# Rows, statistics and router by sequence, routing on 128 partitions, latent attention in one program

**Trace summary.** One profiled execution on the slowest core, in us unless ns is written; L12 is line 12 of the kernel. 1 busy time (PEld: TensorE's weight loads), 2 busy tenths in 40 slices (PEclk: granted clock), 3 DMA queues, 4 the chain that ended last, 5 costly groups with the idle time before them and its releaser, 6 DMA issues. The chain is left out here.

```text
span 6031.6 us, 133507 instructions
## 1 busy us (share of the span) xinstructions
PE 5122.0 (85%) x49616; PEld 2615.2 (43%) x49616; DVE 3317.8 (55%) x6356; ACT 3776.5 (63%) x10667; POOL 2134.9 (35%) x1789
## 2 busy tenths in 40 slices
PE   7997999899998999899989999899973189889972
PEld 3223444444443444344444444344431045545562
DVE  4333666466655665566646665566656734434432
ACT  3786788578866877587857787588730045445520
POOL 0112454144424543244414443354400144343304
PEclk8998999999999999999999999899985589988996
DMA  0002333133313333133313332233300100000045
GB/s 21 1 1 89 105 114 123 36 111 108 111 54 99 113 101 99 59 111 108 112 42 108 109 108 79 77 113 108 113 4 1 34 1 2 2 3 1 1 133 48
DMA packets 265398, 416.30 MB, mean 69 GB/s; under 512 B 43602, under 2 KB 87657, under 8 KB 262784
## 3 DMA queue, kind: packets, MB, share of 16 engines
q1 hardware_dynamic: 259920, 399.82, 21.7%
q0 software_dynamic: 4784, 7.45, 1.4%
HBM read 53.12 MB, written 11.53 MB: 11 GB/s over the span
## 5 line engine op out<-in xcount | busy, mean ns | idle before, releaser
L963 ACT ACTIVATE pr<-banks,nm,rnl 128x96 f32<-128x96 f32 x3072 | 1276.0, 442 | 9.7 <-DVE nm L712 3.2
L838 POOL TENSOR_TENSOR pr<-pr,ri 128x768 f32<-128x768 f32 x384 | 564.2, 1469 | 1691.0 <-DVE ri L719 1677.1
L1031 PE MATMUL banks<-xs,wqkv 128*128 128x512 f32 x1536 | 877.9, 668 | 118.6 <-POOL xs L832 78.8
L707 DVE TENSOR_REDUCE banks<-banks 128x8 f32<-128x768 f32 x384 | 371.2, 967 | 662.3 <-PE banks L1098 661.6
L963 ACT ACTIVATION_READ_ACCUMULATOR pr<-banks,nm,rnl 128x1 f32 x3072 | 663.4, 216 | 0.0
L662 DVE TENSOR_TENSOR t<-banks,rot 128x512 f32<-128x512 f32 x768 | 520.2, 677 | 145.1 <-ACT sqs L934 145.0
L848 POOL TENSOR_TENSOR xq<-xcsd,t 128x512 f32<-128x512 f32 x384 | 489.5, 1275 | 156.4 <-DMA t<-t 155.6
L1130 PEld LDWEIGHTS banks<-pt,vb 96*64 96x64 f32 x12288 | 397.2, 140 | 304.4 <-DVE pt L725 201.3
L666 DVE TENSOR_TENSOR xcsd<-banks,rot 128x512 f32<-128x512 f32 x768 | 520.4, 678 | 0.0
L947 ACT ACTIVATE vst<-banks 128x512 f32<-128x512 f32 x384 | 229.3, 597 | 458.9 <-PE banks L1041 449.2
L1283 POOL TENSOR_TENSOR pr<-pr,ri 128x256 f32<-128x256 f32 (+3 forms) x256 | 320.2, 1253 | 515.9 <-DVE ri L1319 515.8
(11 more groups left out here) (306 smaller groups left out, 8554.5 us busy)
## 6 DMA issues: line engine op xcount, KB each, us to landing
t<-t SPq DMA_DIRECT2D x1536, 128.0 KB, 2.1
vb<-vst SPq DMA_DIRECT2D x192, 384.0 KB, 4.3
vb<-vst SPq DMA_DIRECT2D x192, 256.0 KB, 3.6
vb<-vst SPq DMA_DIRECT2D x96, 128.0 KB, 4.8
wqkv<-p_Wqkv SPq DMA_DIRECT2D x7, 1536.0 KB, 8.3
wup<-p_wup SPq DMA_DIRECT2D x16, 512.0 KB, 4.5
rot<-c_rot SPq DMA_DIRECT2D x7, 1024.0 KB, 7.5
vb<-vst SPq DMA_DIRECT2D x96, 64.0 KB, 3.8
```

What stands on the lines that cost most here:

```text
L707: dve.tensor_reduce(maxima.rearrange("p (l a) -> p l a", a=2), scored.rearrange("p a (l k) -> p l a k", k=KB), AX.X, ALU.max, negate=True)\
L838: pool.tensor_tensor(probs, probs, m.ri[:, i % 2, :].unsqueeze(2).to_broadcast([P, 2 * PH, KB]), ALU.mult).then_inc(s["norm"], 1)
L963: last = act.activation(m.pr[:, i % 2, pl, a, :], s_ps[:, a, pl * KB:(pl + 1) * KB], ACT.Exp, bias=m.nm[:, i % 2, 2 * pl + a:2 * pl + a + ...
L1031: pe.matmul(ring(g, n), m.wqkv[:, col:col + P], m.xs[:, g // 2 % 2, :], start=True, stop=True)\
```

**Old kernel.**

| | us |
|---|---|
| median of 3 runs | 6035.57 |
| profiled execution / its span | 6033.39 / 6031.6 |
| first copy of the rows starts | 4502.3 |
| statistics start | 4507.8 |
| router's first copy | 4551.4 |
| routing's first instruction (VectorE) | 4607.0 |
| routing's last instruction ends | 4782.8 |
| latent attention's first instruction (VectorE) | 4801.9 |
| first pass ends / second begins | 5271.2 / 5277.2 |
| second pass ends | 5755.8 |
| first gather of the last stage | 5927.1 |
| end of span | 6031.6 |

**Reference program.**

```python
xn = layernorm(x)                       # 4096 tokens x 128
x = x + attn1(xn) + moe(xn)
# attn1: latent attention, 16 heads of 64, causal, per sequence
lat = xn @ w_kv_down; k, v = split(lat @ w_kv_up); q = xn @ w_q
y = softmax(mask(q @ k.T / 8)) @ v;  y @ w_out
# moe: 32 experts, top 2, at most 160 tokens per expert
st = [mean, std, min, max, l2, share of |xn| < 1e-6]      # per token
probs = softmax(gelu([xn, st] @ r1.T + r1_b) @ r2.T)
routed = the two best experts of each token
idx = per expert, the 160 routed tokens of highest prob   # ties: earlier token first
out = sum over the experts of weight * expert(xn[idx])
```

**Patch.** It does four things. The stages of rows, statistics and router become one stage that works sequence by sequence: ScalarE copies the rows out of PSUM and sums the squares, VectorE reduces, GpSimd makes one comparison, and the standard deviation comes from the sum of squares. Routing keeps the four quarters of the tokens on 128 partitions (32 experts x 4) throughout; the four sorted lists are merged by maxima and a bitonic network, and TensorE adds up counts over the quarters. The loads of the latent attention's weights and the zeroing run inside the routing stage. The latent attention is one program of 8 sequences with no loop, and the indirect sends are issued one by one, each after a normalization in the second half of a sequence's steps. The ring of the last stage grows from 4 to 16 tiles.

```diff
-            pool.wait_ge(s["ids"], 1)
-            for t in range(LR * KT):
-                for j in range(2):
-                    pool.indirect_dma_start(d["s_in"], bass.IndirectOffsetOnAxis(ap=m.slotb[:, j, t:t + 1], axis=0),
-                                            m.xrb[:, t, :], None,
-                                            bounds_check=SLOTS - 1, oob_is_err=False).then_inc(s["sent"], 16)
-            for n in range(LR * NI):
+            def send(k):
+                t, j = divmod(k, 2)
+                pool.indirect_dma_start(d["s_in"], bass.IndirectOffsetOnAxis(ap=m.slotu[:, j, t:t + 1], axis=0),
+                                        m.xr[:, t, :], None,
+                                        bounds_check=SLOTS - 1, oob_is_err=False).then_inc(s["sent"], 16)
+            sends = 0
+            for n in range(B * NI):
                 normed(n)
-            pool.wait_ge(s["sent"], 16 * 2 * LR * KT)
+                if n % NI >= NI // 2 and sends < 2 * B * KT:
+                    send(sends)
+                    sends += 1
+            pool.wait_ge(s["sent"], 16 * 2 * B * KT)
...
+def rows_router(nc, m, d):
+    with stage(nc, "router", "w", "turned", "row", "sq", "under", "small", "mean", "most", "least", "few", "scaled",
...
+                act.wait_ge(s["turned"], c + 1)
+                act.activation(m.xr[:, here(c), :], tiles(c), ACT.Copy).then_inc(s["row"], 1)
+                act.wait_ge(s["row"], c + 1)
+                for t in range(KT):
+                    last = act.activation(m.sq2[:, t, :], m.xr[:, c * KT + t, :], ACT.Square,
+                                          accum_out=m.red[:, 0, c * KT + t:c * KT + t + 1])
+                last.then_inc(s["sq"], 1)
+            act.wait_ge(s["dev"], 1)
+            act.activation(m.stats[:, :, 4], m.red[:, 0, :], ACT.Sqrt, bias=m.zcol).then_inc(s["root"], 1)
+            act.activation(m.stats[:, :, 1], m.red[:, 1, :], ACT.Sqrt, bias=m.zcol).then_inc(s["root"], 1)
...
+            turn(0)
+            for c in range(B + 1):
+                if c + 1 < B:
+                    turn(c + 1)
+                if c < B:
+                    hidden(c)
+                if c:
+                    scored(c - 1)
...
+            def small(c):
+                dve.wait_ge(s["under"], c + 1)
+                dve.scalar_tensor_tensor(out=m.sqr[:, here(c), :], in0=m.xr[:, here(c), :], scalar=-1e-6,
+                                         in1=m.sqr[:, here(c), :], op0=ALU.is_gt, op1=ALU.mult).then_inc(s["small"], 1)
+            def few(c):
+                dve.wait_ge(s["small"], c + 1)
+                dve.tensor_reduce(stat(5, c), m.sqr[:, here(c), :], AX.X, ALU.add).then_inc(s["few"], 1)
             for c in range(B):
+                if c:
+                    small(c - 1)
+                dve.wait_ge(s["row"], c + 1)
+                dve.tensor_reduce(stat(0, c), m.xr[:, here(c), :], AX.X, ALU.add).then_inc(s["mean"], 1)
+                dve.tensor_reduce(stat(2, c), m.xr[:, here(c), :], AX.X, ALU.min).then_inc(s["least"], 1)
+                dve.tensor_reduce(stat(3, c), m.xr[:, here(c), :], AX.X, ALU.max).then_inc(s["most"], 1)
+                if c:
+                    few(c - 1)
...
+    latent = [(m.w_kvd, d["L1_attn_w_kv_down"]), (m.w_kvu, d["L1_attn_w_kv_up"]), (m.w_q1, d["L1_attn_w_q"]),
+              (m.w_o1, d["L1_attn_w_out"].rearrange("(k p) d -> p k d", p=P))]
...
+            pool.memset(m.zrow, 0.0).then_inc(s["z"], 1)
+            pool.wait_ge(s["z"], 1)
+            pool.dma_start(d["s_in"][0:SLOTS, :].rearrange("(p a) d -> p a d", p=P),
+                           m.zrow.unsqueeze(1).to_broadcast([P, SLOTS // P, D])).then_inc(s["zeroed"], 16)
+            pool.dma_start(d["s_out"][SLOTS:SLOTS + 1, :], m.zrow[0:1, :]).then_inc(s["zeroed"], 16)
+            pool.wait_ge(s["zeroed"], 32)
+        @block.sync
+        def _(sp):
+            sp.dma_start(m.quarters, d["c_quarters"]).then_inc(s["io"], 16)
+            for dst, src in latent:
+                sp.dma_start(dst, src).then_inc(s["loaded"], 16)
+            sp.wait_ge(s["loaded"], 16 * len(latent))
...
+            pe.wait_ge(s["msk"], 4)
+            for i in range(QT):
+                mm = pe.transpose(m.ps[i // 4][:, i % 4 * P:(i % 4 + 1) * P],
+                                  m.score[:, i, :, :].rearrange("p q e -> p (q e)"), m.ident)
+                if i % 4 == 3:
+                    mm.then_inc(s["t"], 1)
+            pe.wait_ge(s["io"], 17)
+            pe.wait_ge(s["cnt"], 2)
+            pe.matmul(room_ps, m.quarters[:, 0:P], m.cnt[:, 0:1], start=True, stop=False)
+            pe.matmul(room_ps, m.quarters[:, P:2 * P], m.run[:, QT * P - 1:QT * P], start=False, stop=True)\
+              .then_inc(s["room"], 1)
+            pe.wait_ge(s["cnt"], 3)
+            pe.matmul(off_ps, m.quarters[:, P:2 * P], m.run[:, QT * P - 1:QT * P], start=True, stop=True)\
+              .then_inc(s["off"], 1)
...
+            for q in range(4):
+                part = slice(q * QT, (q + 1) * QT)
+                dve.scalar_tensor_tensor(out=m.score[:, :, q, :], in0=m.slotN[:, part, :], scalar=-1.0,
+                                         in1=m.tmpn[:, part, :], op0=ALU.add, op1=ALU.add).then_inc(s["msk"], 1)
+            for i in range(2):
                 dve.wait_ge(s["t"], i + 1)
+                dve.wait_ge(s["own"], i + 1)
+                last = dve.tensor_copy(m.quart[:, i * T:(i + 1) * T], m.ps[i])
...
-            for r in range(NTOP):
-                then(dve.max(m.b8, m.cand))
-                if r < NTOP - 1:
-                    then(dve.match_replace(out=m.cand, in_to_replace=m.b8, in_values=m.cand, imm_value=-2.0))
-            thr = m.b8[:, 7:8]
-            then(dve.tensor_scalar(m.gt, m.scoreE, thr, None, ALU.is_gt))
-            dve.tensor_scalar(m.eq, m.scoreE, thr, None, ALU.is_equal)
-            then(dve.tensor_reduce(m.cnt, m.gt, AX.X, ALU.add))
-            then(dve.tensor_scalar(m.room, m.cnt, -1.0, float(CAP), ALU.mult, ALU.add))
-            then(dve.tensor_tensor_scan(m.run, m.eq, m.eq, 0.0, ALU.add, ALU.bypass))
-            then(dve.tensor_scalar(m.run, m.run, m.room, None, ALU.is_le))
-            then(dve.tensor_tensor(m.run, m.run, m.eq, ALU.mult))
-            then(dve.tensor_tensor(m.gt, m.gt, m.run, ALU.add))
-            then(dve.tensor_scalar(m.eq, m.scoreE, 0.0, None, ALU.is_ge))
-            then(dve.tensor_tensor(m.gt, m.gt, m.eq, ALU.mult))
-            then(dve.tensor_tensor_scan(m.run, m.gt, m.gt, 0.0, ALU.add, ALU.bypass))
-            then(dve.tensor_scalar(m.run, m.run, m.ebase, None, ALU.add))
-            dve.tensor_tensor(m.slotE, m.run, m.gt, ALU.mult).then_inc(s["sl"], 1)
+            then(dve.tensor_tensor(m.merged[:, 0], m.lists[:, 0::2, :], m.lists[:, 1::2, :], ALU.max))
+            at, far = 0, LIST // 2
+            while far:
+                pairs = [m.merged[:, z].rearrange("p l (b h x) -> p (l b) h x", h=2, x=far) for z in (at, 1 - at)]
+                dve.tensor_tensor(pairs[1][:, :, 0, :], pairs[0][:, :, 0, :], pairs[0][:, :, 1, :], ALU.max)
+                then(dve.tensor_tensor(pairs[1][:, :, 1, :], pairs[0][:, :, 0, :], pairs[0][:, :, 1, :], ALU.min))
+                at, far = 1 - at, far // 2
+            pair = m.merged[:, at]
+            then(dve.tensor_copy(m.lists[:, 0, 0:CAP], pair[:, 1, CAP - 1::-1]))
+            then(dve.tensor_tensor(m.lists[:, 1, 0:CAP], pair[:, 0, 0:CAP], m.lists[:, 0, 0:CAP], ALU.max))
+            then(dve.tensor_reduce(m.least[:, 0:1], m.lists[:, 1, 0:CAP], AX.X, ALU.min))
+            then(dve.tensor_scalar(m.least[:, 1:2], m.least[:, 0:1], 0.0, -4.0, ALU.is_lt, ALU.mult))
+            then(dve.tensor_tensor(m.least[:, 1:2], m.least[:, 1:2], m.least[:, 0:1], ALU.add))
+            for q in range(4):
+                last = dve.tensor_copy(m.thr[q * E:(q + 1) * E, :], m.least)
+            then(last)
+            then(dve.tensor_scalar(m.gt, m.scoreQ, m.thr[:, 0:1], None, ALU.is_gt))
+            then(dve.tensor_scalar(m.eq, m.scoreQ, m.thr[:, 1:2], None, ALU.is_equal))
+            dve.tensor_reduce(m.cnt, m.gt, AX.X, ALU.add).then_inc(s["cnt"], 1)
+            dve.tensor_tensor_scan(m.run, m.eq, m.eq, 0.0, ALU.add, ALU.bypass).then_inc(s["cnt"], 1)
+            dve.wait_ge(s["room"], 1)
+            then(dve.tensor_scalar(m.room, room_ps, -1.0, float(CAP), ALU.mult, ALU.add))
+            then(dve.scalar_tensor_tensor(out=m.eq, in0=m.run, scalar=m.room, in1=m.eq, op0=ALU.is_le, op1=ALU.mult))
+            then(dve.tensor_tensor(m.gt, m.gt, m.eq, ALU.add))
+            dve.tensor_tensor_scan(m.run, m.gt, m.gt, 0.0, ALU.add, ALU.bypass).then_inc(s["cnt"], 1)
+            dve.wait_ge(s["off"], 1)
+            then(dve.tensor_tensor(m.room, off_ps, m.quarters[:, 2 * P:2 * P + 1], ALU.add))
+            dve.scalar_tensor_tensor(out=m.slotQ, in0=m.run, scalar=m.room, in1=m.gt, op0=ALU.add, op1=ALU.mult)\
+               .then_inc(s["sl"], 1)
...
-            load_latent(nc, m, d)
```

(192 more changed lines are left out.)

48 lines of the change are left out of this document (19 added, 29 removed).

**Forecast.** One engine at a time was the bound: mostly VectorE through latent attention, where GpSimd's sends hold back each pass, then DMA engines last. Savings of 17, 74, 17, 52 and 3 us sum to 163, giving 5872 us, range 5835 to 5910.

**After the run.** Faster: a run takes 2.6% less time than it did.

The changed kernel took 5868.75 us (median of 4 runs, 5863.89 to 5920.32) against 6035.4 us; the ratio is 0.9742, with a 95% interval of 0.9687 to 0.9797. The profiled execution took 5863.89 us, its span is 5862.1 us.

| stage | before | after | gained |
|---|---|---|---|
| all ahead of it (code unchanged) | 4500.2 | 4522.2 | -21.9 |
| rows to router | 105.2 | 67.0 | 38.2 |
| of it: VectorE's first statistics copy to logits | 46.2 | 30.0 | 16.2 |
| routing | 177.4 | 105.0 | 72.4 |
| gap before the latent attention | 19.1 | 1.8 | 17.3 |

The account below looks back on a forecast made before the run.

Parts of the forecast that it names:

- Routing and loads: Routing stage and the VectorE idle gap before the latent attention: 74 us saved in routing, 17 us by moving the loads.
- The merge: In routing, 20 rounds of the second list, 35 us, give way to some twenty operations: 25 us saved.
- the operations on the scores: In routing, operations on 32 x 4096, such as the scan, shrink to a quarter: about 42 of 56 us saved.
- Rows to router: Rows, statistics and router, 104.7 us: rows and statistics become a VectorE-bound pipeline of about 28 us; 17 us saved.
- the router's TensorE chain of some 47 us stays: In the router, TensorE's chain was to keep its length of some 47 us, so nothing was saved there.
- Latent attention: Latent attention stage: net 52 us saved, from the sends, the pipeline restart and the TensorE clock, less a give-back.
- The head: Head of each latent attention pass: 32 sends of 0.97 + 0.30 us hold the pipeline back by 14.83 us.
- restarts a drained pipeline (5271 to 5321), of which about 40 us go: Start of the latent attention's second pass: it restarts a drained pipeline, and about 40 us of this was to go.
- I give back 0.3 us for 64 steps, 19 us: Latent attention: interleaved sends add 1.27 us to steps where GpSimd idled about 1.07 us, a loss of 19 us.
- 15 us without a row: Latent attention: less time at TensorE's lower granted clock was to return about 15 us.
- The rival: Latent attention: 64 interleaved sends each stop GpSimd nearly four microseconds, losing some 170 us, giving 6045 us; slower: chance 0.03.
- Last stage: Last stage: about 3 us saved, as DMA engines are at 8 to 9 tenths and a wider ring lengthens the queue.

**Why the total was right, and where the steps missed.**

**The cause.** The kernel became faster, 5868.75 against 6035.4 us with 5872 forecast, above all because VectorE's serial routing was cut: 177.4 to 105.0 us, by keeping the scores on 128 partitions and merging sorted lists, and 17.3 us more because the loads moved beside it. The kernel before with this part alone took 5957.97 us (ratio 0.9867, 0.9837 to 0.9896). The latent attention (67.2 us in the two traces) and the stages from the rows to the router (38.2) give the rest.

**Routing and loads: right.** Forecast were 74 and 17 us, measured 72.4 and 17.3. The merge gained 25.3 us, where 25 were expected, and the operations on the scores 41.1, where 42 were. Not all of that is the spreading over 128 partitions, as twelve operations over the full width became eight. What lies ahead of the rounds, where 7 us of evacuations were counted, gained 4.6. The 20 rounds on 128 partitions stayed, 50.3 us after 51.7.

**Rows to router: the step that failed is "the router's TensorE chain of some 47 us stays".** Forecast were 17 us, measured 38.2. The rows and statistics went from 51.2 us down to 30.5, a gain of 20.7; 49 to 28 us were forecast, which is 21 and not the 17 that were counted. And the chain did not stay: it went from 46.2 to 30.0 us (from VectorE's first copy of the statistics), because TensorE was granted 1.00 of its clock (2.4 GHz) where it had 0.50 (1.2 GHz). This is the order of its work, and not chance: with the old stages put back, where all 32 transposes of the statistics stand ahead of the matmuls, the chain took 46.2 us and ran 35 us without a pause at 0.50; with the old stages and only the transposes moved between the matmuls it took 33.7 us (one run); with the new stage and an idle time of 45.71 us ahead, as long as with the old stages, it took 30.0 us (one run). Why this order keeps the clock up stays open. The Trainium skill, "TensorE: Matmul & The Clock Gate", section "What's actually happening", makes the lower clock the default and lets activity lift it; the traces agree at the head of the chain, which begins at 0.50 after idle time (4549 to 4554 us in the changed kernel) and then runs at 1.00 (4554 to 4577), and show besides that unbroken matmuls can be held at 0.50.

**Latent attention: 52 us forecast, 67.2 measured, with two steps wrong in opposite ways.** The head was right: the first 32 sends held the pipeline for 14.63 us, the first sequence became 15.4 us shorter without them, and with the sends put ahead again it took 14.1 us longer. The step "restarts a drained pipeline (5271 to 5321), of which about 40 us go" was too large: with two programs of four sequences the break cost 7.3 us net, since a sequence that does not prepare the next ends after 85.3 us instead of 107.2; with the 14.8 us of sends behind the break that makes 22 us. In the two traces of the old loop the sequences on both sides of the break took 24.5 and 33.6 us more than in the changed kernel, the latter at a lower clock (0.87 against 1.00 in the sequence ahead of the break). The step "I give back 0.3 us for 64 steps, 19 us" for the interleaved sends was wrong: a sequence with sends and one without both take 107.2 us. I had compared a send of 1.27 us with one row's idle time of 1.07 us; with sends GpSimd's step takes 2.68 us, about the pace of the same steps without sends (2.67 us from 5317.48 to 5320.15), and the turning of the probabilities comes three steps after the scores, so GpSimd may lag. The rest of the gain goes with the clock: TensorE's mean granted clock in this stage was 0.89 and 0.91 in the two traces of the old code and 0.92 to 0.95 in the four of the new, and the second sequence, with the same work, took 114.7 us at 0.90 before and 107.2 us at 1.00 after. The stage took 953.9 and 938.9 us with the old code, 886.8 to 904.0 with the new, and the means differ by 52.4 us. Whether the change itself raised the clock, for which the forecast counted 15 us without a row, is not shown: the old code also ran the second sequence in 107.2 us at 1.00 in one of its traces. That the means meet the forecast is two errors that cancelled.

**The rival.** Feared were 6045 us, from interleaved sends that each stop GpSimd for nearly four microseconds while they wait for descriptors. They did not come: interleaved sends take 1.01 us, against 0.97 us back to back. The Trainium skill, "SBUF — State Buffer", section "SBUF: two separate sides", says that VectorE and GpSimd share a pair of ports under an exclusive lock, which the instruction that starts first holds. The trace agrees for VectorE's copy of a sequence's input, which took 0.43 us with GpSimd idle and 1.16 us when it started beside a running GpSimd instruction (4754.98 to 4756.02 us); no send was held up so.

**Last stage: 3 us forecast, -3.1 measured, and neither can be told from the spread.** With a ring of 4 it took 104.5 and 107.5 us in two traces, with 16 it took 105.6 to 108.4 us in six. The reason given, that a wider ring only lengthens the queue, was right: a gather lands after 13.4 instead of 8.4 us, with the DMA engines equally busy.

**The sum.** Forecast were 163 us, the stages gave 191.5 in the two traces, and the unchanged part ahead of them took 21.9 us longer in the profiled execution. It ends anywhere from 4500.2 to 4532.3 us in eight traces. Without that the total would have come out some 22 us lower. So the nearness of 5872 to 5868.75 is partly luck.

**What to carry to other kernels.**

An operation on 32 partitions over 4096 elements costs nearly four times one on 128 partitions over 1024 (8.68 against 2.28 us for the scan): spread a serial stage over all partitions before anything else. Before pricing a break in a pipeline by the idle time around it, count the work that moves from one side to the other: here 32 us, from the end of the first pass to the first maximum of the second, were 7.3 us net, beside the sends. And give an engine that runs ahead or behind by a few steps its mean pace, not one row's idle time, when work is added to it.

**What the runs showed of the hardware.**

TensorE can be held at 0.50 of its clock while it is busy without a pause: 35.00 of 35.00 us with the old router, which makes all transposes of the statistics before its matmuls. The same matmuls with the transposes between them ran at 1.00. The old router too reached 1.00 (4555 to 4561 us) at the end of its transposes, and fell in the matmuls behind them. In the changed kernel as well the clock fell only after the last transposes, to 0.58 between 4577.0 and 4582.7 us. What in this order keeps the clock up stays open.

Executions of equal code differ by tens of microseconds, and the time goes with the granted clock: the changed kernel's four runs took 5863.89, 5865.68, 5871.81 and 5920.32 us at mean clocks of 0.929, 0.928, 0.926 and 0.918. Stages compared one by one (routing 104.0 to 105.0 us in all seven traces with the new code) tell much more than the totals.
